# Graph attention on one core: the second half of the values reloaded in four pieces instead of two

### What is the reference?

```python
def reference(x, adj, key, value, Wq, bq, Wk, bk, Wv, bv, Wm, bm):   # x: 4096x512, adj: 4096x4096, fp32
    h = maximum(layernorm(x), 0)
    q = h @ Wq.T + bq;  k = key @ Wk.T + bk;  v = value @ Wv.T + bv
    s = (q @ k.T) / 4096 ** 0.5 * adj
    s = where(abs(s) < 1e-5, -1e9, s)
    return x + (softmax(s) @ v) @ Wm.T + bm
```

### Which lines change?

The load of the second group's values is cut from two transfers of 8 tiles into four of 4 tiles. Each waits for the batch of block 15 that used its four tiles last (counts 125 to 128 in place of 126 and 128). The first two are issued one after the other at the end of round 16 of SyncE's program; the third in round 17 behind the block's first transpose, where the second half was; the fourth behind the block's second transpose. TensorE waits for a piece ahead of each of the first four batches of block 16.

```diff
-        s_vld = [sem(f"s_vld{i}") for i in range(2)]
+        s_vld = [sem(f"s_vld{i}") for i in range(4)]
...
             def load_vgroup(h):
                 sp.wait_ge(s_vst, 64)
-                sp.wait_ge(s_pv, 8 * (NR - 1) + 6 + 2 * h)
-                sp.dma_start(v_rows[1][:, 8 * h:8 * h + 8, :], v_scr[8 * h:8 * h + 8].rearrange("t p m -> p t m")
+                sp.wait_ge(s_pv, 8 * (NR - 1) + 5 + h)
+                sp.dma_start(v_rows[1][:, 4 * h:4 * h + 4, :], v_scr[4 * h:4 * h + 4].rearrange("t p m -> p t m")
                              ).then_inc(s_vld[h], 16)
...
                 transpose_p(B - 1, 0)
                 if B == NR + 1:
-                    load_vgroup(1)
+                    load_vgroup(2)
                 if NR <= B + 1 < NB:
                     load_q(B + 1)
                 if 0 < B < NB:
                     sp.wait_ge(s_amax, 4 * B)
                     load_adj(B, 1)
                 transpose_p(B - 1, 1)
+                if B == NR + 1:
+                    load_vgroup(3)
...
                 load_row(B, 0)
                 if B == NR:
                     load_vgroup(0)
+                    load_vgroup(1)
...
-                if b == NR and q in (0, 2):
-                    pe.wait_ge(s_vld[q // 2], 16)
+                if b == NR and q < 4:
+                    pe.wait_ge(s_vld[q], 16)
```

### Where does the old version spend its time?

The page is one execution under the profiler, slowest core; times in us unless marked ns, Lnnn a source line. Parts: engine busy times, 40 slices in busy tenths (PEclk is TensorE's granted clock), DMA queues, the critical chain, the costliest instruction groups (busy, mean ns, idle before and its releaser), DMA issues.

```text
span 1554.3 us, 19277 instructions
## 1 busy us (share of the span) xinstructions
PE 1496.1 (96%) x7194; PEld 721.1 (46%) x7194; DVE 1146.9 (74%) x1949; ACT 685.9 (44%) x869; POOL 117.4 (8%) x103
## 2 busy tenths in 40 slices
PE   7886899999999999999999999999999999999998
PEld 3443444555544555555454443444444444444443
DVE  5666588887879778787887565777777777777774
ACT  3355545555555544554554333333333333333332
POOL 0102200000001000000001000111101111011100
PEclk9888999999999999999999999999999999999999
DMA  9359818677775768677674988666666666676654
GB/s 356 124 167 257 202 52 211 175 163 178 181 199 143 196 175 210 156 176 186 165 190 131 300 236 259 173 170 175 173 173 173 173 173 173 173 172 173 173 123 108
DMA packets 425392, 282.31 MB, mean 182 GB/s; under 512 B 363601, under 2 KB 363601, under 8 KB 425042
## 3 DMA queue, kind: packets, MB, share of 16 engines
q1 hardware_dynamic: 425298, 281.07, 69.2%
HBM read 147.86 MB, written 42.99 MB: 123 GB/s over the span
## 4 chain that ended last, share of the span: by engine, by line
PE 84%; DVE 5%; DMA 5%; SPq 3%; issue 2%; ACT 1%; POOL 0%; DVEq 0%; ACTq 0%
PE bank L730 40%; PE bank L672 35%; PE bank L642 5%; DMA arena<-arena 2%; SPq L349 1%; PE bank L635 1%; DMA arena<-in_L_gnn_key_dram 1%; SPq L427 1%; PE bank L569 1%; PE bank L582 1%; DMA arena<-k_scr 1%; DVE arena L1069 1%; DVE arena L1054 1%; DVE arena L1048 0%; DMA arena<-in_L_gnn_Wm_dram 0%
## 5 line engine op out<-in xcount | busy, mean ns | idle before, releaser
L730 PE MATMUL bank<-arena 128*128 128x512 f16 x3072 | 707.6, 381 | 7.2 <-DMA arena<-arena 7.2
L672 PE MATMUL bank<-arena 128*128 128x512 f16 x2688 | 624.5, 380 | 3.9 <-DMA arena<-k_scr 3.3
L730 PEld LDWEIGHTS bank<-arena 128*128 128x128 f16 x3072 | 301.3, 98 | 373.4 <-DMA arena<-arena 8.9
L672 PEld LDWEIGHTS bank<-arena 128*128 128x128 f16 x2688 | 262.8, 98 | 317.9 <-DVE arena L1262 5.3
L908 ACT ACTIVATE arena<-arena 128x1024 f32<-128x1024 f32 x128 | 134.9, 1054 | 406.8 <-DVE arena L1277 406.8
L916 ACT ACTIVATE arena<-arena,neg_max 128x2048 f32<-128x2048 f32 x64 | 128.0, 2000 | 133.1 <-DVE neg_max L1296 133.1
L1277 DVE SCALAR_TENSOR_TENSOR arena<-arena,c_all 128x1024 f32<-128x1024 f32 x128 | 168.2, 1314 | 19.2 <-DVE arena L1254 3.2
L1289 DVE CUSTOM_DVE_ANT_0 arena<-arena 128x1024 f32<-128x1024 f32 x128 | 158.6, 1239 | 19.1 <-DVE arena L1286 1.0
L1304 DVE SCALAR_TENSOR_TENSOR arena<-arena 128x1024 f16<-128x1024 f32 x128 | 155.9, 1218 | 4.0 <-ACT arena L930 4.0
L1250 DVE SCALAR_TENSOR_TENSOR arena<-bank,inv_qk,arena 128x512 f32<-128x512 f32 x64 | 48.0, 750 | 138.1 <-PE bank L672 138.1
L930 ACT ACTIVATE arena<-arena 128x1024 f16<-128x1024 f32 x128 | 134.2, 1048 | 11.6 <-DMA arena<-arena 10.6
(11 more groups left out here) (163 smaller groups left out, 894.5 us busy)
## 6 DMA issues: line engine op xcount, KB each, us to landing
arena<-in_adj_dram SPq DMA_DIRECT2D x64, 1024.0 KB, 6.2
q_scr<-arena SPq DMA_DIRECT2D x16, 896.0 KB, 5.8
arena<-q_scr SPq DMA_DIRECT2D x16, 896.0 KB, 5.7
arena<-in_L_gnn_value_dram SPq DMA_DIRECT2D x8, 1024.0 KB, 14.3
arena<-in_x_dram SPq DMA_DIRECT2D x16, 512.0 KB, 4.9
arena<-in_L_gnn_key_dram SPq DMA_DIRECT2D x8, 1024.0 KB, 8.0
arena<-in_L_gnn_key_dram SPq DMA_DIRECT2D x32, 256.0 KB, 3.3
o_scr<-arena SPq DMA_DIRECT2D x32, 256.0 KB, 3.0
```

The lines of the kernel that those rows point to most:

```text
L672: ins = nc.tensor.matmul(bank[target][:, :], q7[b % 2][:, hq, qo, f * P:(f + 1) * P], k7[u][:, :, ko, hk, f, :], start=(first and i == 0), ...
L730: last = nc.tensor.matmul(bank[O_BANK + r][:, :], pT[j % 2][:, hp, q % 2 * 4 + k, :], v16[:, t, hv, :], start=(t == 0 and i == 0), stop=(t ...
```

### How fast was the old version?

| | before |
|---|---|
| time, median of 3 runs | 1553.18 us (1549.17 to 1555.71) |
| the profiled execution | 1556.06 us, span 1554.3 us |
| TensorE matmuls busy | 1496.1 us (96%) |
| VectorE busy | 1146.9 us (74%) |
| ScalarE busy | 685.9 us (44%) |
| mean DMA rate | 182 GB/s |
| L730, 3072 matmuls | 707.6 us busy, 7.2 us idle before |
| L672, 2688 matmuls | 624.5 us busy, 3.9 us idle before |
| `arena<-v_scr`, 2 transfers of 2048 KB | 8.5 us from issue to landing |

### What did the forecast say?

The prediction took TensorE to bound the kernel where the change acts, only late data costing time. Removing the 3.61 us wait and the slow restart was to save 6.3 us in all, giving 1547 us, range 1543 to 1551.5.

### Did it help?

New time over old: 0.9961, so close to no change.

The changed kernel takes 1548.48 us (median of 16 runs, 1546.02 to 1551.81) against 1555.03 us of the kernel before in the same comparisons (16 runs, 1549.17 to 1560.42): 6.55 us less, ratio 0.9961 with a 95% interval of 0.9949 to 0.9972. The profiled execution has a span of 1546.8 us. L733 is now the line that was L730, L675 the one that was L672.

A forecast was written before the change was run, and what follows sets the result against it.

The forecast's parts named there:

- The wait would go: Near 953 us, before the L730 matmuls that begin at 956.49 us: TensorE's 3.61 us wait for block 16's second transpose disappears.
- The slow restart: Right behind that wait, 12 matmuls took 5.30 us at a granted clock of 0.51; this was to go too.
- The sum: Next L730 group starts near 958.1 us instead of 964.33: 952.88 plus two batches of 2.59 us, saving 6.3 us.
- The transpose landing near 949 us: Second transpose of the first pass over the new values: lands near 949 us, ahead of 952.88 us when TensorE ran dry.
- Its issue near 941.3 us: That second transpose was to be issued near 941.3 us, where the kernel before issued it at 942.94 us.
- the third piece: Third load of values: issued one counter step ahead of the old 941.30 us, near 936 us, with queries and adjacency following.
- The 1.6 MB said to be left at the transpose's issue: In the queue near 941.3 us: about 1.6 of 2.9 MB issued ahead remains, at 1 MB in some 3 us.
- The fourth piece, landing near 954 us: Last load of values, issued behind the second transpose: lands near 954 us and is used near 958 us.
- The slower outcome: Fourth piece and row loads after it make the next transposes late, with another clock drop: about 1558 us; slower: chance 0.03.

### Why was the prediction right?

The main cause: the reload of the second group's values had held up one DMA transpose of probabilities, for which TensorE stood still 3.61 us and then ran its next matmuls at the lower clock, 6.44 us in all. The change takes the last quarter of the reload out from ahead of that transpose and gets the third quarter out early. The transpose is then issued 1.6 us earlier, as SyncE has less to issue between the end of the batch that it waits for and the transpose itself, and lands 10.0 us after its issue in place of 13.5. That is 1.4 us before TensorE wants it, and the kernel goes from 1555.03 to 1548.48 us. A kernel without any reload takes 1548.24 us, so nothing of the reload that these runs resolve is left on the path.

- The wait would go. Right: the stretch around it takes 29.79 us in place of 36.22, against 29.78 us with the reload left out.
- The slow restart would go with it. Right, and it is over a third of the gain: of the 6.44 us lost, 2.83 us came behind the wait, at a granted clock of 0.51. It was read from one trace, though, and other traces lost 1.86 us in such a place. The slow stretch lies near the lower of TensorE's two levels, 1.2 GHz against 2.4; the matmuls there followed one another every 0.43 us, and every 2.59 / 12 = 0.216 us at the full clock. The Trainium skill, page "TensorE: Matmul & The Clock Gate", section "Wait — 56ns, not 53.3ns?", gives 426.7 and 215.7 ns from start to start for matmuls of 512 columns at these two clocks; the trace agrees.
- The sum, 6.3 us from two batches of 2.59 us behind the point where TensorE had run dry, with nothing later to absorb it. Right: 6.43 us in the two traces, 6.55 us between the medians. The time of 1547 us that followed from it lay 1.5 us under the measured one, because the kernel before, from which it was reckoned, also measured higher over 16 runs, 1555.03 in place of 1553.18 us.
- The transpose landing near 949 us, an estimate from a rate of 1 MB in 3 us. Its issue near 941.3 us came out, its landing was put too early: it landed at 950.3 us in a trace that runs 1.0 us ahead of the old one, so at 951.3 us in the old trace's count. The spare time was 1.4 us and not the 4 us that the estimate gave, so the forecast held by a margin smaller than its own error here. Most of the 2.3 us is the third piece: it was put near 936 us, halfway between the two old loads, but stood behind the first transpose of the same block, which held SyncE until 936.83 us, and left at 936.92 us, or 937.9 us in the old trace's count. From its issue to the landing of the transpose 13.4 us passed, against the estimate's 13. The 1.6 MB said to be left at the transpose's issue don't follow from the estimate's own rate: the 5.3 us from 936 to 941.3 us, at 1 MB in 3 us, leave 1.1 of the 2.9 MB. And the 11.47 us that it gives as what the old transpose took are the time in which that held SyncE; it landed after 13.5 us.
- The fourth piece, landing near 954 us for use near 958 us. The spare time was again smaller: 948.38 + 6.7 = 955.1 us, for a batch at 956.91 us, and the next transpose, issued behind the fourth piece, landed at 951.09 + 9.4 = 960.5 us, for a batch at 962.09 us. The slower outcome that the prediction named, a late fourth piece or late transposes behind it, was less than 2 us away. With the whole second half behind the transpose the values did come late: 5.72 us of waiting for them and 1556.67 us.
- What the prediction did not split: which part of the change does it. The first half in two pieces, its first piece released a step earlier, gave nothing by itself (1556.52 us against 1554.73). Four pieces in the old order gave 1.70 us, the new order with two halves lost 1.94 us, both together gained 6.55 us. The order brings the transpose in time, and the early third piece brings in time the values that this order delays. Whether the finer first half is needed beside them, no run shows.

The transpose shares its queue with the loads issued ahead of it, and its landing followed what stood there: 13.5 and 14.3 us with 2 MB of values, queries and adjacency just issued, 12.6 us where half of these 2 MB had left earlier, 10.0 us with 1 MB of values issued 3.4 us ahead, 9.2 and 7.5 us with queries and adjacency alone. In the last two the queries had left 1.7 and 3.3 us ahead of it; counted from their issue, the transpose landed after 10.9 and 10.8 us. The Trainium skill, page "DMA: Bandwidth & Descriptors", section "Queues, rings and completion order", says that on each DMA engine the descriptors of one issuing engine are consumed in ring order; the landing times of the six kernels agree with that.

### What carries over to other kernels?

When one engine is full from end to end, look at what each urgent small transfer has in front of it in its queue: move bulk that can go earlier into an idle stretch and bulk that can wait behind the urgent one, and check that both are needed, since here either alone gave a quarter of the gain or a loss. Look too at which issues share a release: whatever is issued between the release and the urgent transfer delays its issue, 1.6 us here. A wait of some microseconds cost TensorE more than its length (4.43 us for one of 2.57 us), so getting rid of it wholly is worth more than shortening it: a wait of 2.57 in place of 3.61 us gained 1.70 us, no wait gained 6.55. A run with the transfer left out shows the ceiling, and here that this reload has nothing more to give. The reload of the keys has: in the changed kernel it still costs a wait of 3.48 us with slow matmuls behind it.

```profile
888.17 5.30 PE L675 MATMUL bank<-arena 128*128 128x512 f16 x12 [3.48 <-DMA arena<-k_scr]
```

### What was not expected?

A DMA transpose held SyncE for a good part of its time. The one in question held it until about 2 us before it landed: 11.47 of 13.5 us before, 7.96 of 10.0 after, 7.18 of 9.2, 10.55 of 12.56 and 12.25 of 14.33 us in the experiments with a reload, and 4.72 of 7.5 us without, where it was 2.8 us. The next transpose of the changed kernel held it for 5.78 of 9.4 us. So a load written behind a transpose isn't issued when its own condition is met but when the transpose is nearly through: the fourth piece went out at 948.38 us, though block 15's last batch, begun at 937.48 us, had set it free near 940.2 us.

The loss behind a wait did not follow the wait's length: 1.86, 1.87 and 1.87 us behind waits of 2.57, 4.42 and 5.72 us, and 2.83 us behind 3.61 us. At the reload of the keys, whose waits of 3.26 to 3.81 us the change leaves alone, the 12 matmuls behind the wait took from 4.15 to 5.30 us in the six traces, and the 5.30 us stood behind a wait of 3.48 us. So the size of the slow restart differs from one execution to the next, and a single trace gives it only roughly. Behind the wait of 0.48 us near 913 us, in the kernel before, 12 matmuls took the usual 2.76 us.
